# Side-wise stores, spread spans, a split last piece and an earlier first-token split in a time-warped mixture-of-experts kernel

## The chip, the core and the metric

The kernel runs on one core of a Trainium2 chip. Its engines are TensorE (PE; its weight loads are PEld), VectorE (DVE), ScalarE (ACT), GpSimd (POOL) and SyncE (SP), which here only issues DMAs and waits. The metric is device time in microseconds (us) of one execution. Three timed runs of the kernel before gave 808.74, 810.91 and 812.13 us.

## The reference

Inputs are `x` and `ctx` of 4 batches, 512 tokens and 256 features. First each batch of `ctx` is aligned to the layer-normed `x` by dynamic time warping, then a mixture of 16 experts with a shared expert is added.

```python
def _align_one(small, large):                 # ctx, layernorm(x) of one batch
    D = _pairwise_euclidean(small, large)     # 512 x 512
    R = _dtw_cost(D)                          # R[i,j] = D[i,j] + min(up, left, diagonal)
    i_idx, j_idx, valid = _backtrack(R, T_small, T_large)
    return zeros.at[j_idx].add(small[i_idx] * valid)
x = x + tanh(g_xattn[0]) * xattn(ctx, layernorm(x))
h = layernorm(x)
scores = sigmoid(h @ gate_w.T); topk_score, topk_ids = top_k(scores.T, 256)   # per expert
eo = silu(xin @ gw.T + gb) * (xin @ up_w.T + up_b); eo = eo @ down_w.T + down_b
out = zeros.at[topk_ids].add(eo * topk_score)          # 16 experts, 256 tokens each
shared = (silu(h @ sh_gate.T) * (h @ sh_up.T)) @ sh_down.T
x = x + tanh(g_ffn[0]) * (out + shared)
```

## The kernel before, in words

The program is a row of blocks. At the end of a block all five engines wait for the slowest; within one, each engine runs its instructions in the order they are written, and semaphores pass work between them. No planner decides anything: the order of the code is the order on each engine.

1. `prepare_distances`. Each batch's cost matrix is halved into two sides of 256 rows (from the start and from the end), which are walked at the same time; 8 half matrices (4 batches, 2 sides) by 16 column blocks make the 128 partitions. Rows come in four quarters q of 64 rows. For each batch b of quarter 0, DVE ends a square root in tile `root` (`refine`, L88), SP stores it to the DRAM tensor `distances` (`store_distances`, L99), waits until it has landed, and loads the first 16 rows of those lanes back skewed into `dist` (`load_distances`, L106). Then comes the next batch.
2. `accumulate_costs`. DVE walks 286 steps t: a minimum (L461), a scan (L469) and a shuffle (L453) for each. Rows reach it in pieces of 16 by L106 through four buffers. Quarters 1 to 3 are rooted in between, from steps 30, 92 and 156 (`REFINE`), and stored by four L99 each, whose landing SP awaits before it issues the load of the quarter's first piece, needed at steps 64, 128 and 192. Behind the walk PE compares each piece (L622 to L627), ACT marks the left and diagonal steps (`mark_left` L690, L698, `mark_diag` L705), and DVE turns the marks of a run of pieces into exits (`exits`, L480 to L495). The last run needs the marks of the last piece, which has 14 rows. DVE has the joining of the sides (`cross`) to do meanwhile.
3. `trace_path`. DVE follows the path; beside it ACT and PE split the first expert's weights and the context `C` into high and low parts (L810 to L825).
4. `align`. `span` holds each column's first and last row. For batch 0, PE spreads it over all partitions (L1078); for batches 1 to 3 it goes through DRAM (SP, tile `spanD`). ACT (`begin`, L910) and DVE (`draw`, L999) draw the path matrix, PE multiplies it with `C_parts` (`gather`, L1049), DVE updates `X` (L1006) and its statistics, ACT normalizes (L915, L920), PE transposes (`turn`, L1063), ACT evicts (`turned`, L926, L930), and PE scores (`rate`, L1071).
5. `route`. DVE finds each expert's threshold by 30 rounds of bisection and builds the token lists, with the shared expert on PE, ACT and DVE in between. POOL gathers the first expert's tokens into `xg0` (L1104). The block's end waits for the last stores of `sout`.
6. `run_experts`. Each expert's tokens are transposed (PE L1448) and split into high and low parts (ACT L1499, DVE L1539), then go through up and gate (L1459) and down (L1466), DVE makes `so` (L1562, L1565), and POOL adds it to the output by two indirect DMAs (L1432). POOL awaits the last ones at the end.

Of the kernel before, what the change touches and what calls it, by code (L numbers as in the profile page):

```python
# [12 lines left out]
P = 128  # L13
# [7 lines left out]
NK = 16  # L21
# [8 lines left out]
PIECES = -(-STEPS // PIECE)  # L30
# [65 lines left out]
def store_distances(engine, h, q, b, stored):  # L96

    rows = distance_rows(h, b * SIDES, (q + 1) * ROWS - 1, [[NK * LANE, SIDES], [PITCH, ROWS]])
    engine.dma_start(rows, h["root"][:, b, :]).then_inc(stored, 16)  # L99


def load_distances(engine, h, i, n, lanes, landed):

    skewed = bass.AP(h["dd"].tensor, h["dd"].offset + (BEHIND - (i * PIECE + n - 1)) * PITCH + lanes.start * LANE,
# [4 lines left out]
def prepare_distances(nc, h):  # L109
# [3 lines left out]
    with ctx:  # L113
# [32 lines left out]
        def _(sp):  # L146
# [11 lines left out]
            for b in range(B):  # L158
                sp.wait_ge(newton, 3 * (b + 1))
                store_distances(sp, h, 0, b, h["stored"][b])  # L160
                if b < B - 1:
                    sp.wait_ge(h["stored"][b], 16)
                    load_distances(sp, h, 0, PIECE, slice(b * SIDES * NK, (b + 1) * SIDES * NK), h["dist_in"][0])
# [208 lines left out]
def accumulate_costs(nc, h):  # L372

    ctx = ExitStack()
    with ctx:
# [34 lines left out]
        length = lambda q: min(PIECE, STEPS - q * PIECE)  # L410
        run_of = lambda q: next(c for c, (a, n) in enumerate(RUNS) if a <= q * PIECE < a + n)
        pieces_to = lambda c: -(-(RUNS[c][0] + RUNS[c][1]) // PIECE)
# [3 lines left out]
        def _(sp):  # L416
            sp.wait_ge(h["stored"][B - 1], 16)
            load_distances(sp, h, 0, PIECE, slice((B - 1) * SIDES * NK, P), dist_in[0])
            for i in range(1, PIECES):
                q = i * PIECE // ROWS  # L420
                if 0 < q < Q and i * PIECE % ROWS == 0:
# [3 lines left out]
                    sp.wait_ge(stored[q], 16 * B)  # L425
                if i >= DBUFS:
                    sp.wait_ge(chain, scanned(PIECE * (i - DBUFS + 1) - 1))
# [19 lines left out]
        def _(dve):  # L447
# [15 lines left out]
            def row(t):  # L463

                i, u = t // PIECE, t % PIECE
# [32 lines left out]
            def correct(q, x):  # L498
# [3 lines left out]
                if step == 0:  # L502
                    dve.wait_ge(y_ready, B * (q - 1) + b + 1)
                    if q > 1:
                        dve.wait_ge(stored[q - 1], 16 * B)
                    else:
                        dve.wait_ge(h["stored"][b], 16)
# [101 lines left out]
        def _(pe):  # L609
            def compare(q):  # L610

                n, lo, out = length(q), q * PIECE % RING, pair[q % 2]
                turned = lambda i: out[:, i, 0:n * W].rearrange("p (w t) -> p t w", w=W)
                before, here, least = rows[:, lo:lo + n, :], rows[:, lo + 1:lo + 1 + n, :], upper[:, lo:lo + n, 1:ROW]
                pe.wait_ge(chain, scanned(q * PIECE + n - 1))
                if q and lo == 0:
                    pe.wait_ge(wrapped, q * PIECE // RING)
                if q >= 2:
                    pe.wait_ge(n_evac, q - 1)
                late = q * PIECE >= HALF  # L620
                for i, (one, two) in enumerate(((least, here[:, :, 0:W]), (before[:, :, 1:W + 1], before[:, :, 0:W]))):
                    nc.tensor.matmul(turned(i), ident[:, :], one, start=True, stop=False)  # L622
                    last = nc.tensor.matmul(turned(i), minus[:, :], two, start=False, stop=not late)  # L623
                    if late:
                        pe.wait_ge(numbered, 1)
                        s = q * PIECE - HALF
# [4 lines left out]
            def lean(q):  # L631

                n, c, out = length(q), run_of(q), pair[q % 2][:, 0, 0:length(q) * W]
                at = q * PIECE - RUNS[c][0]
# [4 lines left out]
            def left_at(q):  # L639

                n, c, out = length(q), run_of(q), pair[q % 2][:, 1, 0:length(q) * W]
                t = q * PIECE
# [22 lines left out]
            for q in range(PIECES):  # L665
                compare(q)
                if q:
                    left_at(q - 1)
                lean(q)
                if q in LATER:  # L670
                    distances(*LATER[q])
            left_at(PIECES - 1)

        @block.scalar
        def _(act):
# [9 lines left out]
            def mark_left(q):  # L685

                n, c = length(q), run_of(q)
                at = q * PIECE - RUNS[c][0]
# [12 lines left out]
            def mark_diag(q):  # L701
                n, c = length(q), run_of(q)
                at = q * PIECE - RUNS[c][0]
# [4 lines left out]
            def left_at(q):  # L708
                n, t = length(q), q * PIECE
# [984 lines left out]
```

## Time and profile before

| | us |
|---|---|
| median of three timed runs (808.74 to 812.13) | 810.91 |
| the profiled execution's own time | 816.67 |
| its span, first to last instruction | 815.0 |
| busy: PE, DVE, ACT, POOL | 638.7, 607.9, 351.3, 102.4 |
| mean granted TensorE clock | 0.892 |

The profile is of one execution. Its times start at the first instruction. A row of the timeline has the start, the duration, the engine, the line, the operation with what it writes and reads, how often it stands there in a row and, in brackets, how long the engine had been idle and what ended that. SPq and POOLq are the sequencers that issue DMAs. PEclk is the TensorE clock that was granted, as a share of 2.4 GHz; it has two levels, 1.00 and 0.50. Since blocks follow one another, a microsecond that the last engine of a block saves is a microsecond of the whole, unless another engine of that block is late by then.

### The profile page before, as it was taken

The page shows a single profiled execution, that of the slowest core. Times are in us where ns is not written, and L with a number is a line of the kernel's source. Part 1 is how long each engine was busy: PE and PEld are TensorE (multiplying, and loading weights), DVE is VectorE, ACT ScalarE, POOL GpSimd, SP SyncE. Part 2 cuts the span into 40 slices and gives each one's busy share as a digit, 9 for nine tenths or more (in the row PEclk, how much of TensorE's full clock was granted, in tenths as well). Part 3 has the DMA queues.
Part 4 walks back from the last instruction along what each step waited for, and adds up shares of the span by engine and source line. Part 5 has one row for each costly group of instructions (what it writes and reads, how often), then busy time and mean ns, then how long its engine had stood idle before and what let it go on. Part 6 is the DMA issues. An engine that isn't in the chain of part 4 may idle for free. (4 is left out here: it accounts for less than half of the span.)

```text
span 815.0 us, 10924 instructions
## 1 busy us (share of the span) xinstructions
PE 638.7 (78%) x3514; PEld 480.3 (59%) x3514; DVE 607.9 (75%) x2418; ACT 351.3 (43%) x565; POOL 102.4 (13%) x112
## 2 busy tenths in 40 slices
PE   5349866775556406877899896999999999999993
PEld 3235423332222103466466456999999999999993
DVE  7419969898899689776477831787887888788771
ACT  5514434431222107454301001666666665666650
POOL 3000000000000000100000011033332222223321
PEclk9858988987788657887999998999999999999997
DMA  7022141503300035010620013366665555666311
GB/s 255 28 46 32 49 55 38 66 16 70 42 1 0 0 122 221 17 62 1 193 85 27 13 40 130 143 227 229 219 205 201 189 189 189 201 224 229 108 21 19
DMA packets 65768, 85.59 MB, mean 105 GB/s; under 512 B 42190, under 2 KB 54606, under 8 KB 59182
## 3 DMA queue, kind: packets, MB, share of 16 engines
q1 hardware_dynamic: 59566, 76.23, 28.5%
q0 software_dynamic: 6144, 8.65, 5.5%
q8 instruction: 28, 0.46, 0.2%
q14 instruction: 30, 0.25, 0.1%
HBM read 71.16 MB, written 13.71 MB: 104 GB/s over the span
## 5 line engine op out<-in xcount | busy, mean ns | idle before, releaser
L1459 PE MATMUL ups<-xgT,wt 128*128 128x256 f32 x768 | 118.8, 291 | 4.8 <-DVE xgT L1539 1.4
L1459 PE MATMUL gps<-xgT,wt 128*128 128x256 f32 x768 | 113.6, 284 | 0.0
L1459 PEld LDWEIGHTS ups<-xgT,wt 128*128 128x128 f32 x768 | 101.7, 193 | 13.0 <-DVE xgT L1539 6.0
L1506 ACT ACTIVATE silE<-gps,bT 128x256 f32<-128x256 f32 x128 | 60.8, 475 | 107.7 <-PE gps L1459 107.7
L1459 PEld LDWEIGHTS gps<-xgT,wt 128*128 128x128 f32 x768 | 101.9, 192 | 0.0
L1466 PE MATMUL ops<-wt,hidE 128*128 128x256 f32 x768 | 97.8, 284 | 0.0
L1547 DVE SCALAR_TENSOR_TENSOR hidden_full<-ups,bT,silE 128x256 f32<-128x256 f32 x128 | 61.6, 481 | 43.9 <-ACT silE L1506 41.5
L469 DVE TENSOR_TENSOR_SCAN rows<-upper,entry_ring,dist 128x33 f32<-128x33 f32 x286 | 79.9, 279 | 19.0 <-DMA dist<-distances 14.0
L1466 PEld LDWEIGHTS ops<-wt,hidE 128*128 128x128 f32 x768 | 93.7, 190 | 0.0
L1432 POOL DMA_INDIRECT out_x<-so,ids x32 | 55.8, 1745 | 208.6 <-DVE so L1565 203.7
L1534 DVE TENSOR_TENSOR wt<-wn,wt 128x1024 fp32r<-128x1024 f32 x48 | 58.0, 1221 | 10.7 <-ACT wt L1495 10.7
L690 ACT ACTIVATE signs<-pair 128x1024 f16<-128x1024 f32 (+1 forms) x18 | 18.3, 1018 | 110.3 <-PE pair L623 95.8
L622 PE MATMUL pair<-upper,ident 128*128 128x512 f32 (+1 forms) x36 | 28.9, 897 | 42.7 <-DVE rows L469 42.4
L1317 PE MATMUL pR<-HT,swT 128*128 128x512 f32 x128 | 62.2, 620 | 0.0
L1534 DVE TENSOR_TENSOR wt<-raw,wt 128x1024 fp32r<-128x1024 f32 x42 | 50.7, 1221 | 9.4 <-ACT wt L1495 9.4
L461 DVE TENSOR_TENSOR upper<-rows 128x32 f32<-128x32 f32 x286 | 55.2, 193 | 0.5
L1104 POOL DMA_INDIRECT xg<-token_rows,ids x32 | 34.3, 1072 | 166.2 <-DVE ids L1302 137.7
L1495 ACT ACTIVATE wt<-wn 128x1024 fp32r<-128x1024 f32 x48 | 49.6, 1049 | 0.0
L623 PE MATMUL pair<-rows,minus_one 128*128 128x512 f32 (+1 forms) x72 | 46.6, 736 | 0.0
L1197 ACT ACTIVATE sil<-pR 128x512 f32<-128x512 f32 x16 | 9.6, 597 | 85.8 <-PE pR L1317 85.8
L1552 DVE TENSOR_TENSOR hidE<-hidden_full,hidE 128x512 fp32r<-128x512 f32 x64 | 43.7, 682 | 0.8 <-ACT hidE L1510 0.7
L810 PE MATMUL pC<-wn,ident 128*128 128x512 f32 x24 | 14.6, 694 | 37.6 <-ACT wt L820 34.2
(289 smaller groups left out, 1062.5 us busy)
## 6 DMA issues: line engine op xcount, KB each, us to landing
wn<-w_experts SPq DMA_DIRECT2D x27, 1024.0 KB, 7.5
raw<-w_experts SPq DMA_DIRECT2D x21, 1024.0 KB, 7.1
distances<-root SPq DMA_DIRECT2D x16, 256.0 KB
dist<-distances SPq DMA_DIRECT2D x16, 256.0 KB, 5.0
X<-x SPq DMA_DIRECT2D x4, 512.0 KB, 6.9
C<-in_C SPq DMA_DIRECT2D x1, 2048.0 KB, 14.0
token_rows<-wn SPq DMA_DIRECT2D x1, 2048.0 KB, 8.2
out_x<-sout SPq DMA_DIRECT2D x8, 256.0 KB, 2.1
```

Of the source, the lines that this page charges most:

```text
L461: nc.vector.tensor_tensor(out=upper[:, t % RING, 1:ROW], in0=prev[:, 0:W], in1=prev[:, 1:W + 1], op=ALU.min).then_inc(chain, 1)
L469: nc.vector.tensor_tensor_scan(out=rows[:, slot(t), :], data0=upper[:, t % RING, :], data1=dist[:, i % DBUFS, length(i) - 1 - u, :], initi ...
L623: last = nc.tensor.matmul(turned(i), minus[:, :], two, start=False, stop=not late)
L1317: last = nc.tensor.matmul(bank[2 * v + m % 2][:, :], swT[:, v, kc, ft * P:(ft + 1) * P], HT[:, kc, tg * 512:(tg + 1) * 512], start=(kc == ...
L1432: nc.gpsimd.indirect_dma_start(out=out[:, :], out_offset=bass.IndirectOffsetOnAxis(ap=ids[:, E_ * f + e:E_ * f + e + 1], axis=0), in_=so[: ...
L1459: last = nc.tensor.matmul(ps[ft % 2][:, :], wt[k][:, w, at:at + P], xgT[k][:, x, kc * CAP:(kc + 1) * CAP], start=(kc == 0 and i == 0), sto ...
L1466: last = nc.tensor.matmul(ops[f][:, :], hid[:, x, ft, f * P:(f + 1) * P], wt[k][:, w, at:at + D], start=(ft == 0 and i == 0), stop=(ft == ...
L1495: nc.scalar.activation(wt[e % 2][:, 0, piece(i)], raw[e % 2][:, piece(i)], ACT.Copy).then_inc(w_high, 1)
L1506: nc.scalar.activation(sil[:, ft % 2, :], gps[ft % 2][:, :], ACT.Silu, bias=bT[:, 1, n:n + 1]).then_inc(s_ready, 1)
L1534: nc.vector.tensor_tensor(out=wt[e % 2][:, 1, piece(i)], in0=raw[e % 2][:, piece(i)], in1=wt[e % 2][:, 0, piece(i)].bitcast(F32), op=ALU.s ...
L1547: nc.vector.scalar_tensor_tensor(out=full[:, ft // 2 % 2, units(ft)], in0=ups[ft % 2][:, :], scalar=bT[:, 0, n:n + 1], in1=sil[:, ft % 2, ...
L1552: nc.vector.tensor_tensor(out=hid[:, 1, 2 * pair:2 * pair + 2, :], in0=full[:, pair % 2, :].rearrange("p (t c) -> p t c", t=2), in1=hid[:, ...
```

## The change

- Each `store_distances` is two DMAs, one for each side, with 64 rows of 2 KB each.
- The last piece of 14 rows becomes one of 8 and one of 6. PE compares the last one ahead of the `lean` of the one before.
- In `trace_path` ACT runs one more small operation whose function is that of the later `inverse`.
- In `align` batch 1's spans are spread by PE too; only batches 2 and 3 go through DRAM. PE's and ACT's orders of `turn`, `rate`, `gather(3)`, `turned` and `normalize` are changed.
- In `route` the first expert's tokens are transposed and split beside the shared expert, and the block ends without waiting for the `sout` stores. `so` and `sout` are one buffer now, and DVE and POOL wait for those stores in `run_experts`.
- The last expert's down projection makes its two halves one after the other, POOL waits for each half of `so` apart, and SP awaits the last scatters.

```diff
+START = (*range(0, STEPS - 6, PIECE), STEPS - 6, STEPS)
+PIECES = len(START) - 1
...
 def store_distances(engine, h, q, b, stored):
-    rows = distance_rows(h, b * SIDES, (q + 1) * ROWS - 1, [[NK * LANE, SIDES], [PITCH, ROWS]])
-    engine.dma_start(rows, h["root"][:, b, :]).then_inc(stored, 16)
+    for side in range(SIDES):
+        rows = distance_rows(h, b * SIDES + side, (q + 1) * ROWS - 1, [[PITCH, ROWS]])
+        engine.dma_start(rows, h["root"][side * ROWS:(side + 1) * ROWS, b, :]).then_inc(stored, 16)
...
-            for q in range(PIECES):
+            for q in range(PIECES - 1):
                 compare(q)
                 if q:
                     left_at(q - 1)
+                if q == PIECES - 2:
+                    compare(q + 1)
                 lean(q)
                 if q in LATER:
                     distances(*LATER[q])
+            left_at(PIECES - 2)
+            lean(PIECES - 1)
             left_at(PIECES - 1)
...
             nc.scalar.activation(h["tg"][:, :], h["g"][:, :], ACT.Tanh)
+            nc.scalar.activation(h["warm"][:, :], h["ident"][:, 0:2], ACT.Abs_reciprocal_sqrt, bias=1.0)
...
-        where = lambda s, b, side: span[:, s, b, side, :] if b else bank[B + SIDES * side + s][:, :]
+        SPREAD = 2
+        where = lambda s, b, side: span[:, s, b, side, :] if b >= SPREAD else bank[B * b + SIDES * side + s][:, :]
...
             begin(3)
             inverse(0)
             normalize(0)
+            turned(0)
             inverse(1)
             normalize(1)
-            turned(0)
             inverse(2)
+            turned(1)
             normalize(2)
-            turned(1)
...
             gather(3, range(0, 2))
             pe.wait_ge(g_Te, 1)
             rate(0)
+            gather(3, range(2, ST))
             turn(1)
-            gather(3, range(2, ST))
             rate(1)
             turn(2)
+            turn(3)
             rate(2)
-            turn(3)
             rate(3)
...
-            for i in range(2):
-                sp.wait_ge(so_out[i], 16 * B)
             sp.wait_ge(w1_in, 48)
...
+            act.wait_ge(x_T, 1)
+            nc.scalar.activation(xgT[:, 0, :], bank[5][:, :], ACT.Copy).then_inc(x_high, 1)
...
-            make(REST)
+            make(REST[:-2])
+            pe.wait_ge(x0_in, 32)
+            pe.wait_ge(c_ready, 1)
+            for t in range(4):
+                last = nc.tensor.transpose(bank[5][:, t * P:(t + 1) * P], h["xg0"][:, t % 2, (t // 2) * P:(t // 2 + 1) * P], ident[:, :])
+            last.then_inc(x_T, 1)
+            make(REST[-2:])
...
+            for k in range(2):
+                sp.wait_ge(scattered[k], 32 * (E_ // 2))
...
-                pool.wait_ge(o_ready, 2 * (e + 1))
...
                 for f in range(2):
+                    pool.wait_ge(o_ready, 2 * e + f + 1)
...
-            for k in range(2):
-                pool.wait_ge(scattered[k], 32 * (E_ // 2))
...
+                else:
                     for f in range(2):
-                        for ft in (2 * pair, 2 * pair + 1):
-                            last = down(e, f, ft)
-                    if pair == 1 and e + 1 < E_:
-                        tokens(e + 1)
-                last.then_inc(o_done, 1)
+                        for pair in range(FT // 2):
+                            pe.wait_ge(h_low, e * (FT // 2) + pair + 1)
+                            for ft in (2 * pair, 2 * pair + 1):
+                                last = down(e, f, ft)
+                        last.then_inc(o_done, 1)
```

On SP, in the first block, this is the stretch with quarter 0's stores and the loads behind them; before:

```order
L156 DMA CT<-in_CT 128x3072
L99 DMA distances<-root 2x64x512
L106 DMA dist<-distances 32x16x32
L99 DMA distances<-root 2x64x512
L106 DMA dist<-distances 32x16x32
```

and now:

```order
L158 DMA CT<-in_CT 128x3072
L101 DMA distances<-root 64x512 x2
L108 DMA dist<-distances 32x16x32
L101 DMA distances<-root 64x512 x2
L108 DMA dist<-distances 32x16x32
```

The order stays; what was one DMA of shape 2x64x512 is two of 64x512. On ACT, the end of `align`, from the first normalization on (`sdR` is the inverse, `wn<-X` the normalization, `HT` the eviction); before:

```order
L915 ACTIVATE sdR<-sdR 128x4
L920 ACTIVATE wn<-X,sdR 128x256 x4
L915 ACTIVATE sdR<-sdR 128x4
L920 ACTIVATE wn<-X,sdR 128x256 x4
L926 ACTIVATE HT<-aD 128x512 x2
L915 ACTIVATE sdR<-sdR 128x4
L920 ACTIVATE wn<-X,sdR 128x256 x4
L926 ACTIVATE HT<-aD 128x512 x2
```

and now:

```order
L930 ACTIVATE wn<-X,sdR 128x256 x4
L936 ACTIVATE HT<-aD 128x512 x2
L925 ACTIVATE sdR<-sdR 128x4
L930 ACTIVATE wn<-X,sdR 128x256 x4
L925 ACTIVATE sdR<-sdR 128x4
L936 ACTIVATE HT<-aD 128x512 x2
L930 ACTIVATE wn<-X,sdR 128x256 x4
```

Each eviction of `HT` has moved up, the first ahead of the second inverse. On PE, the end of `route` and the start of `run_experts`; before:

```order
L1317 MATMUL pR<-HT,swT 128x512 x8
L1330 MATMUL pR<-sdT,hid 128x256 x16
L1113 UNCONDITIONAL_BRANCH
L1441 UNCONDITIONAL_BRANCH
L1448 MATMUL trE<-ident,xg 128x128 x4
L1459 MATMUL ups<-xgT,wt 128x256 x6
```

and now:

```order
L1329 MATMUL pR<-HT,swT 128x512 x8
L1384 MATMUL pR<-ident,xg 128x128 x4
L1342 MATMUL pR<-sdT,hid 128x256 x16
L1122 UNCONDITIONAL_BRANCH
L1461 UNCONDITIONAL_BRANCH
L1479 MATMUL ups<-xgT,wt 128x256 x6
```

The four transposes of the first tokens have moved from behind the block's end (the branches) to ahead of the shared expert's last down projections.

## Rows read from the trace of the kernel before

**Rows 1.** Timeline around quarter 0's stores: the first, the last, and what follows.
```profile
25.43 0.60 SPq L99 DMA_DIRECT2D distances<-root  x1
33.56 0.69 DVE L88 SCALAR_TENSOR_TENSOR root<-y,root 128x512 f32<-128x512 f32 x1
...
50.48 0.48 SPq L99 DMA_DIRECT2D distances<-root  x1
55.07 0.20 DVE L461 TENSOR_TENSOR upper<-rows 128x32 f32<-128x32 f32 x1
58.40 3.77 SPq L106 DMA_DIRECT2D dist<-distances  x4
60.56 0.29 DVE L469 TENSOR_TENSOR_SCAN rows<-upper,entry_ring,dist 128x33 f32<-128x33 f32 x1 [5.30 <-DMA dist<-distances]
```
**Rows 2.** Windows: PE, PEld, DVE, ACT, POOL busy, PEclk, DMA share, GB/s.
```profile
33.80:41.80 8.00, 0.00 (x0) 0.00 (x0) 0.45 (x1) 0.00 (x0) 0.00 (x0) 0.57 0.16 41
499.40:500.50 1.10, 0.00 (x0) 0.00 (x0) 0.00 (x0) 0.00 (x0) 0.00 (x0) 1.00 0.70 238
```
**Rows 3.** Page, DMA issues: count, KB each, median us to landing.
```profile
out_x<-sout SPq DMA_DIRECT2D x8, 256.0 KB, 2.1
```
**Rows 4.** The scans' idle time (L469): us, times; and SP around quarter 1.
```profile
  DMA dist<-distances: 14.0, 4
...
79.75 9.71 SPq L99 DMA_DIRECT2D distances<-root  x4
103.59 4.85 SPq L106 DMA_DIRECT2D dist<-distances  x4
```
**Rows 5.** Timeline, the walk's end.
```profile
264.78 1.86 PE L622 MATMUL pair<-upper,ident 128*128 128x448 f32 x2 [2.70 <-DVE rows L469]
274.58 0.24 DVE L480 COPY into<-into 128x31 f16<-128x31 f16 x1 [4.91 <-ACT points L705]
```
**Rows 6.** Timeline, `trace_path`: a table load, and the last of ACT and DVE.
```profile
318.13 1.28 ACT L822 ACT_TABLE_LOAD   x1
337.95 1.23 DVE L793 TENSOR_TENSOR alone<-span,own 128x1024 f16<-128x1024 f16 x1
337.97 0.60 ACT L825 ACTIVATE C_parts<-pC 128x512 fp32r<-128x512 f32 x1 [0.49 <-PE pC L811]
```
**Rows 7.** Timeline, `align`.
```profile
340.97 2.73 DVE L999 SCALAR_TENSOR_TENSOR path<-aD,row_id,begun 128x512 fp32r<-128x512 f32 x4 [1.79 <-ACT begun L910]
342.43 7.00 PE L1049 MATMUL aD<-C_parts,path 128*128 128x256 f32 x30 [0.15 <-DVE path L999]
349.62 2.74 DVE L999 SCALAR_TENSOR_TENSOR path<-spanD,row_id,begun 128x512 fp32r<-128x512 f16 x4 [5.93 <-ACT begun L910]
373.67 3.75 PE L1071 MATMUL aD<-HT,wn 128*128 128x256 f32 x8 [3.84 <-ACT HT L926]
391.66 0.38 ACT L957 ACTIVATE score<-aD 128x256 f32<-128x256 f32 x1
```
**Rows 8.** Timeline, `route`'s end and the first experts on PE.
```profile
490.63 7.17 PE L1330 MATMUL pR<-sdT,hid 128*128 128x256 f32 x32 [1.41 <-DVE hid L1212]
503.31 1.65 PE L1459 MATMUL ups<-xgT,wt 128*128 128x256 f32 x6 [1.41 <-DVE xgT L1539]
524.52 0.98 PE L1459 MATMUL ups<-xgT,wt 128*128 128x256 f32 x6
543.09 0.98 PE L1459 MATMUL ups<-xgT,wt 128*128 128x256 f32 x6
```
**Rows 9.** Window as rows 2, the experts' start.
```profile
503.30:509.40 6.10, 6.09 (x28) 6.09 (x29) 0.54 (x2) 0.95 (x2) 2.99 (x3) 0.50 0.90 327
```
**Rows 10.** The tail; its last row is POOL's in the answer on line L1374 (ns, start).
```profile
802.31 0.72 DVE L1565 TENSOR_SCALAR so<-tmpE,xg,tg 128x256 f32<-128x256 f32 x2
805.67 1.55 POOL L1432 DMA_INDIRECT out_x<-so,ids  x1 [0.30 <-issue]
...
L1374 POOLq DRAIN  x1: 5109/5109/5109, 809.6 to 809.6; - x1
```

More of the change, by code:

```diff
@@ L463, in row @@
             def row(t):
-                i, u = t // PIECE, t % PIECE
+                i = next(q for q in range(PIECES) if t < START[q + 1])
+                u = t - START[i]
                 if u == 0:
@@ L880, in _ @@
             sp.wait_ge(span_out, 16)
-            for b in range(1, B):
+            for b in range(SPREAD, B):
                 sv = h["spans"][:, b * SIDES:(b + 1) * SIDES, :]
@@ L884, in _ @@
                              bass.AP(sv.tensor, sv.offset, [[0, P], [BD * S, 2], [1, SIDES * S]])).then_inc(span_in[b], 16)
-            for b in range(1, B):
+            for b in range(SPREAD, B):
                 sp.wait_ge(span_in[b], 16)
@@ L1074, in rate @@
                     last.then_inc(s_done, 1)
-            for side in range(SIDES):
+            for bd in range(SPREAD * SIDES):
                 for s in range(2):
-                    last = nc.tensor.matmul(bank[B + SIDES * side + s][:, :], h["select"][:, side:side + 1].to_broadcast([P, P]),
+                    last = nc.tensor.matmul(bank[2 * bd + s][:, :], h["select"][:, bd:bd + 1].to_broadcast([P, P]),
                                             h["alone"][:, s, :, :].rearrange("p k w -> p (k w)"), start=True, stop=True)
@@ L1426, in _ @@
                 gather_tokens(nc, h, e, xg[e % 3], x_in[e % 3])
+            for i in range(2):
+                pool.wait_ge(h["so_out"][i], 16 * B)
             for e in range(E_):
-                pool.wait_ge(o_ready, 2 * (e + 1))
                 if e:
@@ L1607, in build @@
         left = lambda stack, name, shape, dt=F32: stack.enter_context(nc.sbuf_tensor(name, shape, dt, side="left"))
+        h["sout"], h["xgT0"] = sb("sout", [P, 2, 2 * D]), sb("xgT0", [P, 2, KC * CAP], F32R)
+        h["so_out"] = [ctx.enter_context(nc.semaphore(f"so_out{i}")) for i in range(2)]
         h["xg0"], h["bT"] = sb("xg0", [P, 2, HROW]), sb("bT", [P, 2, E_ * FT])[:, :, :]
@@ L1611, in build @@
                 h["span"], h["alone"], h["select"] = left(shared, "span", [P, 2, W], F16), left(shared, "alone", [P, 2, NK, W], F16), left(shared, "select", [P, BD], F16)
-                h["g"] = left(shared, "g", [P, 2])
+                h["g"], h["warm"] = left(shared, "g", [P, 2]), left(shared, "warmC", [P, 2])
                 with ExitStack() as walk:
```

98 lines of the change are left out of this document (53 added, 45 removed).

## The prediction

> **What bounds the kernel now.** I read the page first: no engine is full (PE busy 638.7 of 815.0 us, DVE 607.9), so the question goes block by block. Then I read the timeline of each block for the rows with idle time in brackets, and for each the releaser and what stood behind it; then SyncE's rows around the stores; last the windows, for the DMA share and the granted clock. The reader is to see five places where the engine that ends a block waits. DVE's first scan starts at 60.56 although the last square root of quarter 0 ends at 33.56 + 0.69 = 34.25: four stores in series stand between [rows 1]. The scans wait again for DMAs, 14.0 us in 4 waits, the first of 5.30 included [rows 4]. At the walk's end DVE waits 4.91 us for marks [rows 5]. In `align` it waits 5.93 us for batch 1's spans [rows 7]. PE is idle most of 497.80 to 503.31, between the shared expert and the first expert [rows 8]. From there PE bounds the experts, 543.09 - 524.52 = 18.6 us each, and nothing of the change touches the ones in the middle.
>
> **Quarter 0's stores.** The last store is issued at 50.48 and has landed at 58.40, 7.9 us for 256 KB; the first is issued at 25.43, so the four with the loads between them take 33.0 us [rows 1]. While one runs, the DMA share is 0.16, that is 2.6 of 16 engines, at 41 GB/s. A store of the same size from `sout` has a share of 0.70 at 238 GB/s [rows 2] and lands in 2.1 us [rows 3]. The old store's outermost dimension is the 2 sides; the new ones and that of `sout` have 64 or 128 rows there. So I give a pair of halves 0.5 us for the second issue (an issue takes 0.48) and 2.1 to land, 2.6 in all. The ends are 2.1 and the old 7.9. Now the roots set the pace: the last is there at 34.25, the store before it may hold SP till about 34.8, it lands at 37.4, and the load behind it takes the 58.40 to 60.56 of before, 2.2: 39.6. The other condition is the block's end: DVE's first operation of the walk ends at 55.27, 4.8 behind the issue at 50.48 [rows 1]. With the second issue this is 34.8 + 0.5 + 4.8 = 40.1, and it is what is late next. I take 40.5: a gain of 20.0, between 0 and 20.8.
>
> The Trainium skill speaks against this edit: "DMA: Bandwidth & Descriptors", Rules for kernel authors, says of two transfers to disjoint partition halves not to bother, since both run on the same 16 engines, and to use one of 128 partitions. By that the term would be 0, the first rival below. Its section on why a DMA increments its semaphore by 16 says that a DMA uses the largest number up to 16 that divides the outermost dimension of both sides, so 2 before and 16 now. With 2 engines the first rule's ground is missing; the trace agrees with the second, by the share of 0.16.
>
> **Quarters 1 to 3.** Four stores issued from 79.75 to 89.46 have landed by 103.59 [rows 4], 24 us for four in the queue. The last half should now land near 89.5 + 0.5 + 2.1 = 92.1, 11.5 us earlier. The three later waits are 14.0 - 5.3 = 8.7 us together, so none of them can outlast that; I take all 8.7. SP issues 8 DMAs for 4, 2 us more, spread over the roots. What comes next is the marks: DVE runs up to 10 us nearer behind PE and ACT, and if they are late for the exits or for the later roots, part of the 8.7 comes back. Ends: 3 and 8.7.
>
> **The last piece.** Behind the last scan PE compares 14 rows from 264.78, and DVE goes on at 274.58; of these 9.8 us it waits 4.91, so its own work ends at 269.67 [rows 5]. The compare ends before ACT's marks and takes about 6.8 of the 9.8. Of 14 rows 6 are left behind the scan, so 6/14 of 6.8, 2.9 us; about 1 us must be added, as the bank must first be evicted, and some 2.5 to 3 for ACT's marks, which now stand in line behind those of the 8 rows. That gives 264.8 + 1 + 2.9 + 2.7 = 271.4, and at full clock 270.2. I take a gain of 3.5; ends 1.5 and 4.9, the whole wait.
>
> **The warm operation.** ACT gets a table load, 1.28 us, and an operation of 0.2 ahead of its evictions, which alternate with PE's matmuls, so the delay reaches its last one: 338.57 + 1.5 = 340.05. DVE ends at 339.18 [rows 6]. The block gets 0.9 us longer (ends 0 and 1.5). In `align` a load of the same kind goes.
>
> **`align`.** DVE's draw of batch 1 starts at 349.62. Without the trip through DRAM it follows batch 0's, which ends at 340.97 + 2.73 = 343.70, as soon as ACT's first begun row is there, 0.7 later: 344.4, a gain of 5.2. The table load held DVE up by some 0.4 more. Hidden costs: four more spreading matmuls and a wait for two path tiles put the first gather back by 0.7 us; it takes 7.0 us for 30 matmuls [rows 7] and would end near 349.8, and DVE first wants its result at 350.2, behind its constants. Uncovered it would cost those 0.7. Batch 2's spans are now first in the DRAM queue and should land when batch 1's did. From the new order: PE waited 3.84 us until 373.67 for the first eviction of `HT` [rows 7], which is now ahead of the second normalization, and each `turn` and `rate` behind it moves up; the block ends on this chain of `turn`, eviction, `rate`, and the score at 391.66. I take 2.9 of the 3.84, since DVE's statistics are next. The sum is 8.5, its ends 4 (PE at the low clock throughout) and 10.5.
>
> **`route` and the first expert.** The shared expert's last matmul ends at 490.63 + 7.17 = 497.80, the first expert's starts at 503.31 [rows 8]. What stays between is DVE's last eviction (0.8), SP's issue (0.4) and the block's end (0.4): 499.4, a gain of 3.9. The transposes fit into PE's 1.41 us of idle time ahead of 490.63, ACT's and DVE's halves of the split beside the down projection; nobody waits behind them. Then the clock: it is 0.50 from 503.30 to 509.40 [rows 9], after that idle stretch, and the first expert takes 524.52 - 503.31 = 21.2 us where the second takes 18.6 [rows 8]. With 1.6 us of idle time, like the 1.41, I expect the high clock and 2.6 us more; ends 0 and 3.
>
> **The tail.** `so` is ready at 803.03. With one half of `tmpE` made early and POOL going on the first half of `so`, it starts 0.65 us earlier. SP's waiting for the landing instead of POOL lets POOL's DRAIN of 5.11 us start behind the last issue, at 805.67 + 1.55 = 807.2, not at 809.6 [rows 10]: 2.2 us, or 0 if the DRAIN itself waits for the landing.
>
> **The sum.** 20.0 + 8.7 + 3.5 - 0.9 + 8.5 + 3.9 + 2.6 + 0.65 + 2.2 = 49.2 us. From the profiled execution's 816.67 this is 767.5. That execution lies 5.8 above the median of 810.91; taken from the median, the forecast is 762.
>
> **Rivals.**
> - *The stores don't get faster* (4%): two halves share the same few engines, or the time is that of the write itself. For it: it is the same data. Against it: the `sout` store. Then 20.0 and 8.7 are missing: 790.
> - *Slower: the halves run one after the other, each as long as the old store* (2%). For it: both stand in one queue. The price is 7.9 us in each of four stores in quarter 0, 31.6, and up to 24 more behind each later quarter, 72: 811 - 20.5 + 104 = 894. It decides from the point where a pair takes 1.3 us more than the old 7.9, as 16 such pairs then eat the other terms' 20.5. The 2.1 us speak against it.
> - *The low clock stays* (20%) at the walk's end, in `align` and at the first expert: 1.2, 3.5 and 2.6 us are missing, 769. For it: PE still has idle stretches ahead of all three. Against it: they are shorter.
> - *The marks bound the walk* (12%): DVE waits for PE and ACT instead of the DMAs, 5 to 8 of the 8.7 come back: 769.
>
> The forecast itself has 61%, and 1% is left for no visible change. A change within 0.5%, 4 us, could not be told from none here. Faster has 0.97 (the forecast, the first, third and fourth rival), same 0.01, slower 0.02. The terms' best ends give 756; both clock and marks against me give 775. The range is 756 to 775.
>
> **What would show it.** The new profile should show: DMA shares far above 0.16 while the stores run, the first scan near 40.5, and no scan waiting for `dist` later on; the wait ahead of L480 at the walk's end near 1 us; the end of `trace_path` on ACT; `align` some 8 us shorter; the first expert's matmul 1.6 us behind the shared expert's last, at clock 1.00; and POOL's DRAIN starting at its last issue. A store that still takes over 5 us would make the forecast wrong at its root, as would a new wait for marks of several us.

## The result, and the profile after

The changed kernel takes 769.14 us (median of 4 runs, 768.24 to 770.73) against 810.31 us before: a ratio of 0.948, with a 95% interval of 0.945 to 0.951, so 41.2 us less. The time is inside the range of the forecast, 7.1 us above its point of 762. The sum of the steps was 49.2 us.

The page's head and two of its lines, of the kernel after (the DMA line has count, KB each, median us to landing):

```profile
span 767.3 us, 10983 instructions
...
PEclk9877999979878568999999999999999999999998
...
distances<-root SPq DMA_DIRECT2D x32, 128.0 KB, 2.4
```

Each block ends when the last of the five engines has drained, so the ends of the DRAINs cut a trace into blocks. The table has the lengths in us. The kernel before stands in it twice: as profiled for the forecast (816.67 us), and in a second profile (811.88 us) of the first experiment, whose time is near the timed median.

| block | before | before, second profile | after |
|---|---|---|---|
| distances of quarter 0 | 50.9 | 50.8 | 37.0 |
| walk | 246.3 | 243.8 | 231.1 |
| `trace_path` | 41.4 | 42.3 | 44.5 |
| `align` | 52.9 | 52.2 | 41.4 |
| `route` | 108.9 | 107.2 | 105.5 |
| experts | 313.7 | 313.0 | 307.0 |

The five blocks that the change was to shorten are shorter; `trace_path` is 2 to 3 us longer. The rows, stage by stage, all of the kernel after:

SyncE (timeline: start, duration, line, idle time in brackets) around the last store of quarter 0, and DVE's first scan:

```profile
35.99 1.14 SPq L101 DMA_DIRECT2D distances<-root  x2
38.95 4.25 SPq L108 DMA_DIRECT2D dist<-distances  x4
42.58 0.28 DVE L472 TENSOR_TENSOR_SCAN rows<-upper,entry_ring,dist 128x33 f32<-128x33 f32 x1 [1.24 <-DMA dist<-distances]
```

A pair of stores takes 2.95 us from issue to the load behind it, where the old one took 7.9 [rows 1], and the first scan starts at 42.58, not at 60.56. The bracket says that it is still a DMA that is waited for, but for 1.24 us only, and in the whole walk it is the only such wait, where there were 14.0 us before [rows 4].

The window of that last store (PE, PEld, DVE, ACT, POOL busy, PEclk, DMA share, GB/s):

```profile
35.99:38.90 2.91, 0.00 (x0) 0.00 (x0) 0.53 (x2) 1.11 (x2) 1.10 (x10) 0.50 0.55 113
```

The share is 0.55, against 0.16 before [rows 2].

The walk's end, PE, then ACT, then DVE:

```profile
240.53 0.56 PE L625 MATMUL pair<-upper,ident 128*128 128x192 f32 x2 [0.86 <-ACT N L718]
242.69 0.31 PE L640 MATMUL pair<-points,pick 128*128 128x256 f16 x1
243.04 0.47 ACT L712 ACTIVATE points<-pair,half 128x256 f16<-128x256 f32 x1 [2.65 <-PE pair L640]
244.90 0.42 ACT L712 ACTIVATE points<-pair,half 128x192 f16<-128x192 f32 x1 [0.24 <-PE pair L640]
245.35 0.23 DVE L483 COPY into<-into 128x31 f16<-128x31 f16 x1 [3.07 <-ACT points L712]
```

DVE still waits 3.07 us, where about 1 was forecast. The third row tells why: ACT waited 2.65 us for the `lean` of the eight rows, which the program issues behind the compare of the six, and that compare could not start before an eviction (first row): it starts 3.2 us behind the last scan, which ends at 237.34, where the working had 1.

`trace_path`: ACT, PE, and the last of ACT and DVE:

```profile
290.06 0.20 ACT L829 ACTIVATE tg<-g 128x2 f32<-128x2 f32 x1
290.27 1.28 ACT L830 ACT_TABLE_LOAD   x1
291.56 0.20 ACT L830 ACTIVATE warmC<-ident 128x2 f32<-128x2 f32 x1
294.91 0.60 ACT L833 ACTIVATE wt<-pC 128x512 fp32r<-128x512 f32 x1 [1.19 <-PE pC L818]
292.40 2.05 PE L817 MATMUL pC<-wn,ident 128*128 128x512 f32 x2 [5.84 <-ACT wt L833]
293.45 1.42 PE L818 MATMUL pC<-wt,minus 128*128 128x512 f32 x1
312.48 0.60 ACT L833 ACTIVATE C_parts<-pC 128x512 fp32r<-128x512 f32 x1 [0.49 <-PE pC L818]
308.74 1.23 DVE L800 TENSOR_TENSOR alone<-span,own 128x1024 f16<-128x1024 f16 x1
```

The load and the operation put ACT back by 1.5 us as forecast. PE is idle for 5.84 us instead of 3.40, and then its pairs take 2.05 and its singles 1.42 us, where they take 1.02 and 0.80 at the high clock; by the block's end ACT has lost 2.2 us more against the profile of the forecast, and 0.7 more against the second profile of before, which has some low clock of its own in this place. ACT ends at 313.08 and DVE at 309.97: the block ends 3.1 us behind DVE.

`align`, DVE's first two draws, and the first expert on PE behind the shared expert:

```profile
314.88 2.73 DVE L1009 SCALAR_TENSOR_TENSOR path<-aD,row_id,begun 128x512 fp32r<-128x512 f32 x4 [4.91 <-ACT begun L920]
318.36 0.75 DVE L1009 SCALAR_TENSOR_TENSOR path<-aD,row_id,begun 128x512 fp32r<-128x512 f32 x1 [0.76 <-ACT begun L920]
...
451.42 7.17 PE L1342 MATMUL pR<-sdT,hid 128*128 128x256 f32 x32 [0.97 <-DVE hid L1220]
460.26 0.95 PE L1479 MATMUL ups<-xgT,wt 128*128 128x256 f32 x6 [1.67 <-PEq L1122]
```

The wait of 5.93 us in front of batch 1's draw [rows 7] is now 0.76, and of the 5.5 us between the shared expert and the first expert [rows 8] 1.67 are left. The experts' start has the high clock from its first matmul (window, columns as above), where it was 0.50 [rows 9]:

```profile
460.20:466.30 6.10, 6.04 (x50) 6.07 (x51) 1.87 (x4) 1.95 (x5) 4.05 (x4) 1.00 0.85 229
```

### The profile page after: what moved, and what is told of

Its sections match the earlier page's. It is cut to its first block and busy times, and to the rows that moved or that the text cites. A ratio compares the mean times of both kernels' runs of the same rounds, so it can differ in the third digit from the quotient of the medians.

```text
span 767.3 us, 10983 instructions
## 1 busy us (share of the span) xinstructions
PE 625.4 (82%) x3533; PEld 472.8 (62%) x3533; DVE 608.2 (79%) x2418; ACT 351.8 (46%) x570; POOL 106.4 (14%) x112
## 5 line engine op out<-in xcount | busy, mean ns | idle before, releaser
L1454 POOL DMA_INDIRECT out_x<-sout,ids x32 | 59.9, 1873 | 200.2 <-DVE sout L1593 195.3
L697 ACT ACTIVATE signs<-pair 128x1024 f16<-128x1024 f32 (+2 forms) x19 | 18.5, 973 | 91.3 <-PE pair L626 81.9
L625 PE MATMUL pair<-upper,ident 128*128 128x512 f32 (+2 forms) x38 | 27.4, 811 | 32.4 <-DVE rows L472 31.2
L626 PE MATMUL pair<-rows,minus_one 128*128 128x512 f32 (+2 forms) x76 | 44.5, 673 | 0.0
```

Source lines behind the costliest of these rows:

```text
L1454: nc.gpsimd.indirect_dma_start(out=out[:, :], out_offset=bass.IndirectOffsetOnAxis(ap=ids[:, E_ * f + e:E_ * f + e + 1], axis=0), in_=so[: ...
```

## The experiments

Every ratio is to the kernel before, run beside it on the same chip. The median of before was 809.7, 810.8 and 812.5 us on the three chips of the experiments, so a difference of one or two microseconds between two experiments is read from their traces and not from their medians.

**1. The kernel before, once more**, to learn what the 5.8 us were by which its profiled execution lay above the median. Nothing is edited.

> The kernel before, profiled and timed once more. Its profiled execution took 816.67 us, the median of its timed ones is 810.3; the sum of the forecast was made in the first and taken off the second. Theory A: the 6 us belong to that one execution (some stretch of it ran at the lower TensorE clock); a second profile then takes 809 to 813 us, and the 6 us are found in one or two blocks, at a lower granted clock than here. Theory B: profiling this kernel costs 6 us each time; the second profile then takes 816 to 817 again, with the same block lengths (50.9, 246.4, 41.4, 52.9, 108.9, 313.7). The timed median is 810 by both.

Measured: 811.08 us (12 runs), ratio 1.001 [0.999, 1.003]; the profiled execution 811.88. Theory A: the 4.8 us between the two profiles are 2.5 in the walk, 1.7 in `route`, 0.6 in `align`, 0.7 in the experts and 0.2 in the first block, less 0.9 in `trace_path`. The instructions are the same; the granted clock differs. At the walk's end, the first row from the profile of the forecast, then two of the second profile:

```profile
264.70:274.60 9.90, 8.29 (x16) 2.86 (x16) 4.39 (x24) 2.67 (x4) 0.00 (x0) 0.71 0.00 1
```

```profile
264.70:271.90 7.20, 5.63 (x17) 1.86 (x16) 4.43 (x24) 3.35 (x5) 0.00 (x0) 1.00 0.00 1
271.88 0.23 DVE L480 COPY into<-into 128x31 f16<-128x31 f16 x1 [2.17 <-ACT points L705]
```

At clock 1.00 the wait for the last marks is 2.17 us, at 0.71 it was 4.91 [rows 5]. More than half of the wait that the last-piece step was sized on belonged to one execution.

**2. The stores by side alone**, put into the kernel before.

```diff
-    rows = distance_rows(h, b * SIDES, (q + 1) * ROWS - 1, [[NK * LANE, SIDES], [PITCH, ROWS]])
-    engine.dma_start(rows, h["root"][:, b, :]).then_inc(stored, 16)
+    for side in range(SIDES):
+        rows = distance_rows(h, b * SIDES + side, (q + 1) * ROWS - 1, [[PITCH, ROWS]])
+        engine.dma_start(rows, h["root"][side * ROWS:(side + 1) * ROWS, b, :]).then_inc(stored, 16)
```

> The kernel before with the stores of root by side alone (two DMAs of 64 partitions for one of 128; the waits count them). Theory A: the stores carry the largest part: the first scan at 42 to 43 us instead of 60.6 (18 us), and the three later waits of the scans for their DMAs go (8.7 us, of which the marks may take back 2), so 784 to 787 us against 810.3. Theory B: the first scan moves, but what the later quarters save is paid back by waits for marks on DVE: 792 us. Theory C: the gain of the whole change comes from the other parts: 810.

Measured: 782.8 us, ratio 0.966 [0.964, 0.969]: 27 us less, a little more than theory A said. The first scan starts at 42.48. From there to DVE's last operation ahead of the final marks it is 199.4 us against 209.4, so the later quarters give 10.0, more than the 8.7 of the scans' own waits; the marks took nothing back. On the contrary, the wait for the marks of the second run of pieces went from 1.90 us (at 220.19 in the second profile of before) to 0.47 (at 192.42).

**3. The stores undone in the changed kernel** (the diff of 2 backwards).

> The changed kernel with the stores as before (one DMA of both sides), all else kept. Theory A: the parts add up, so it loses what the stores gave, 25 us: 792 to 796 us. Theory B: with the walk faster at its end and the blocks behind it cheaper, the stores matter less here than in the kernel before: 785. Theory C: no loss, 769.

Measured: 796.1 us, ratio 0.983 [0.980, 0.985]: 27.0 us above the changed kernel. The stores give the same 27 us with and without the rest; the parts add up.

**4. Two stores, cut by columns**, so that each still has the two sides outermost.

```diff
+    for side in range(SIDES):
+        rows = bass.AP(h["dd"].tensor, h["dd"].offset + (BEHIND - (q + 1) * ROWS + 1) * PITCH + b * SIDES * NK * LANE + side * (S // 2),
+                       [[NK * LANE, 2], [PITCH, ROWS], [1, S // 2]])
+        engine.dma_start(rows, h["root"][:, b, side * (S // 2):(side + 1) * (S // 2)]).then_inc(stored, 16)
```

> The kernel before with two DMAs for each store as in the change, but cut by columns and not by side: each carries both sides, so the outermost dimension stays 2, with 256 of 512 columns, 128 KB as in the change. Theory A, the outermost dimension decides how many engines a store gets: the DMA share while a store runs stays near 0.16, a pair takes 7 to 10 us, the first scan stays at 59 to 66 us, and the kernel takes 808 to 830 us against 810. Theory B, two smaller DMAs are what helps: shares as with the stores by side, the first scan at 42.5, 783 us.

Measured: 814.67 us, ratio 1.005 [1.003, 1.007]. SyncE around the last pair, and its window:

```profile
51.16 1.02 SPq L101 DMA_DIRECT2D distances<-root  x2
59.09 2.31 SPq L108 DMA_DIRECT2D dist<-distances  x3
```

```profile
51.20:59.00 7.80, 4.86 (x18) 4.25 (x19) 2.85 (x12) 3.12 (x4) 1.70 (x13) 0.50 0.17 44
```

The number of DMAs, their 128 KB and the bytes are those of the change; the share is 0.17 and the pair takes 7.93 us, as the single store did. That two DMAs run instead of one gives nothing; what gives 27 us is the outermost dimension, 64 instead of 2. (A row here is 1 KB, not 2. A gain from two DMAs that the shorter rows just ate up is not excluded by the time alone; against it speaks the share, which stayed that of the old store.)

**5. Without the warm operation.**

```diff
-            nc.scalar.activation(h["warm"][:, :], h["ident"][:, 0:2], ACT.Abs_reciprocal_sqrt, bias=1.0)
```

> The changed kernel without the warm operation in trace_path. Theory A: ACT's evictions start 1.5 us earlier, PE's idle stretch ahead of them is 4.3 us or less and PE keeps or regains the high clock, so the block ends on DVE again: trace_path 41.2 to 41.5 us instead of 44.5; in align the table load comes back and costs DVE 0.4 to 1.3 us: 766 to 768 us against 769.1. Theory B: the low clock comes without it too, and the block gets 1.5 us shorter only: 768. Theory C: the table load costs as much in align as it saves here: 769.

Measured: 767.4 us (764.4 to 771.6), ratio 0.946 [0.944, 0.949]; the difference to the changed kernel, 1.7 us, is too small for these intervals. The profile is clearer: `trace_path` takes 43.6 us, not 41.3. ACT starts its evictions 1.5 us earlier in the block, PE's idle stretch is 4.48 us, and the low clock comes all the same:

```profile
292.42 2.04 PE L817 MATMUL pC<-wn,ident 128*128 128x512 f32 x2 [4.48 <-ACT wt L832]
```

That is theory B. `align` is 0.5 us longer, as the table load is back. So of the 2.2 us by which `trace_path` grew from the second profile of before, 0.9 went with the operation and 1.3 stayed without it. Whether the operation has a part in these 1.3 is open: in the five profiles without it PE's idle stretch is 3.4 to 4.5 us and the block takes 41.4 to 43.6 us, in the six that have it in this place 5.2 to 6.0 and 43.9 to 44.8.

**6. The last 14 rows in one piece again.**

```diff
-START = (*range(0, STEPS - 6, PIECE), STEPS - 6, STEPS)
+START = (*range(0, STEPS, PIECE), STEPS)
...
-            for q in range(PIECES - 1):
+            for q in range(PIECES):
                 compare(q)
                 if q:
                     left_at(q - 1)
-                if q == PIECES - 2:
-                    compare(q + 1)
                 lean(q)
```

> The changed kernel with the walk's last 14 rows marked in one piece again. Theory A: at the high clock the split costs more than it saves, since lean of the 8 rows now stands behind the compare of the 6, and that one behind an eviction; DVE's last wait for the marks is 2.2 us, as in the kernel before at the high clock, instead of 3.1 to 4.1 in the three profiles with the split: 0.9 to 2 us faster than the changed kernel, 767 to 768. Theory B, that of the forecast: the split gives 3.5 us, so 772 to 773 without it, and a last wait of over 5 us.

Measured: 769.02 us, ratio 0.948 [0.946, 0.950], the changed kernel's own. DVE's last wait is again 2.17 us:

```profile
244.36 0.24 DVE L483 COPY into<-into 128x31 f16<-128x31 f16 x1 [2.17 <-ACT points L708]
```

The walk is 0.7 us shorter than with the split, which this time alone could not tell; its `route` ran at a lower clock for its first 20 us and gave 1.5 us back. The first row is of this run, the second of the kernel after:

```profile
354.00:374.00 20.00, 19.22 (x52) 9.68 (x52) 11.53 (x55) 3.46 (x5) 0.00 (x0) 0.83 0.79 270
```

```profile
354.00:374.00 20.00, 18.58 (x60) 9.54 (x60) 13.51 (x64) 4.57 (x8) 0.00 (x0) 1.00 0.79 270
```

The forecast's 3.5 us are excluded: without the split nothing got slower.

**7. Batch 1's spans through DRAM again** (`SPREAD = 1`), the new order kept.

> The changed kernel with batch 1's spans through DRAM again, the other reordering of align kept. Theory A: draw of batch 1 waits for them again and align gets 5.2 us longer (41.4 to 46.6), so 774 us against 769.1, and the other 5 to 6 us of the block's gain are those of the new order. Theory B: the later work of the block has slack that takes it up, 2 us or less: 770 to 771. Theory C: nearly all of the block's 10.8 us comes from the spans: 778 and more.

Measured: 772.46 us (768.7 to 775.4), ratio 0.953 [0.950, 0.955]: 3.3 us more; `align` takes 43.9 us in the profile, 2.5 more, between theories A and B. Batch 1's draw starts 8.05 us into the block, against 5.24 with the change and 10.4 in both profiles of before. The missing part is not slack but the trip itself: the store of the spans had landed 1.57 us after its issue here. In the 13 profiles of this study it takes either 1.6 us (seven of them) or 3.1 to 3.7 (six), the longer time in both profiles of the kernel before. With the longer trip, as there, the draw would start those 5.2 us later; no run with the new order had it so.

**8. The old order in `align`**, the spans from TensorE kept.

```diff
             normalize(0)
-            turned(0)
             inverse(1)
             normalize(1)
+            turned(0)
             inverse(2)
...
             rate(0)
-            gather(3, range(2, ST))
             turn(1)
+            gather(3, range(2, ST))
             rate(1)
```

> The changed kernel with the order of align's turns, normalizations and ratings as before, batch 1's spans still from TensorE. Theory A: the block's gain of 10.8 us is 5.2 from the spans and the rest from the order, so align takes 41.4 + 5.2 = 46.6 us here, and the kernel 774 to 775. Theory B, the forecast's sizes: the order gives 2.9: align 44.3, 772. Theory C: with the spans early the order gives less than 1 us.

Measured: 775.57 us, ratio 0.955 [0.951, 0.958]. `align` takes 45.7 us, 4.3 more than with the new order: nearer to theory A. Its profiled execution is 5.9 us longer than the changed kernel's; the walk is 2.4 longer, 1.1 of them in the last wait, which was 4.1 us here with no edit near it, and the first block 0.7 shorter.

**9. GpSimd waits for the last scatters again.**

```diff
+            for k in range(2):
+                pool.wait_ge(scattered[k], 32 * (E_ // 2))
```

> The changed kernel with GpSimd, not SyncE, waiting for the last scatters to land. Theory A: GpSimd's DRAIN takes 5.1 us from the moment it starts, so it starts 2.3 us later, behind the landing, and the experts' block gets 2.2 to 2.4 us longer: 309.4 us instead of 307.04, and 771.4 in all. Theory B: the DRAIN waits for the landing itself and is short behind it, as the one of route is with 0.2 us: no difference, 307.0 and 769.

Measured: 769.51 us, ratio 0.947 [0.944, 0.951]; the experts' block takes 309.5 us, where six profiles of the changed kernel and its relatives have 307.04 to 307.10. GpSimd's DRAIN, the first row of the kernel after, the second of this one (ns, start):

```profile
L1392 POOLq DRAIN  x1: 8207/8207/8207, 758.8 to 758.8; - x1
```

```profile
L1392 POOLq DRAIN  x1: 5116/5116/5116, 764.4 to 764.4; - x1
```

After, it begins once the last issue is queued and ends at 767.04, 5.1 us behind that issue's end at 761.91, and so lies over the landing; here it begins behind the landing and takes 5.1 us from there. Theory A in the trace, by 2.5 us. The timed medians do not show it (0.4 us more, with intervals of 0.3% each): that part of the verdict stays with the trace.

**10. Four edits that the trace of the changed kernel suggests.** The tables and `tanh` ahead of the wait for the weights; banks of their own for the last two pieces, and a new order of their marks; each of quarter 0's stores ahead of the load of the one before; the last expert's first half scaled early.

```diff
-            act.wait_ge(w_in, 48)
+            act.wait_ge(g_in, 32)
+            nc.scalar.activation(h["tg"][:, :], h["g"][:, :], ACT.Tanh)
+            nc.scalar.activation(h["warm"][:, :], h["ident"][:, 0:2], ACT.Abs_reciprocal_sqrt, bias=1.0)
+            act.wait_ge(w_in, 48)
...
+        pair_of = lambda q: pair[q % 2] if q < PIECES - 2 else pair[q - PIECES + 4]
...
+            mark_left(PIECES - 1)
+            mark_diag(PIECES - 2)
+            mark_diag(PIECES - 1)
+            left_at(PIECES - 2)
             left_at(PIECES - 1)
...
-                if b < B - 1:
-                    sp.wait_ge(h["stored"][b], 16 * SIDES)
+                if b:
+                    sp.wait_ge(h["stored"][b - 1], 16 * SIDES)
```

> The changed kernel with four edits that its trace suggests. First, tanh and the warm operation stand ahead of the wait for the weights in trace_path, the two gains loaded first: PE has no idle stretch of 5.8 us there, the block ends on DVE, 41.2 instead of 44.5 us (3.1 less). Second, the last two pieces of the walk have banks of their own, and ACT and PE mark them in a new order: DVE's last wait of 3.1 us goes (up to 3.1 less; rival: marks are late by 1 to 2 us still). Third, SyncE issues each store of quarter 0 ahead of the load of the one before: the first scan 0.9 us earlier. Fourth, the last expert's first half is scaled ahead of the second half's bias: the last scatter is issued 1.8 us earlier. If all hold: 8.9 us less, 760 us. Rival: the low clock comes back in other places, as it moves with PE's idle stretches, and takes a third of it: 763.

Measured: **760.14 us**, ratio 0.938 [0.936, 0.941], 9.0 us less than the changed kernel (8.3 between the two profiled executions). By block against it: the first 1.4 us shorter, the walk 2.7, `trace_path` 2.3, the experts 1.8. DVE's last wait for marks, and PE ahead of the evictions:

```profile
241.26 0.23 DVE L484 COPY into<-into 128x31 f16<-128x31 f16 x1 [1.75 <-ACT points L715]
...
286.65 0.67 PE L825 MATMUL pC<-wn,ident 128*128 128x512 f32 x1 [3.03 <-ACT wt L841]
```

The first scan starts at 40.01, 2.6 us earlier, of which 0.7 is this execution's (its first store is issued at 25.39, not 26.10), and with no wait for a DMA; the marks go from 3.07 to 1.75, so that edit gives 1.3 of its 3.1. `trace_path` still ends on ACT, since the low clock comes behind the 3.03 us too.

**11. The same, with ACT's high and low parts interleaved**, so that PE has no idle stretch in `trace_path`.

```diff
+            AHEAD = 2
+            for m in range(len(HIGHS) + AHEAD):
+                if m < len(HIGHS):
...
+                if m >= AHEAD:
+                    for n in (2 * (m - AHEAD), 2 * (m - AHEAD) + 1):
```

> The four edits of the run before, and ACT's high parts in trace_path cast two ahead of the low parts they belong to, not all before: PE has no idle stretch of 3.0 us and the low clock does not come back inside the block. Theory A: ACT ends by 303, the block ends on DVE, whose work takes 41.1 us: trace_path 41.4 instead of 42.2, and 0.8 us less in all, 759.3 us. Rival: ACT's longer occupation by PE's pace makes its end no earlier: 760.1, as before.

Measured: 761.31 us (759.1 to 764.6), ratio 0.937 [0.933, 0.941]: not to be told from 10. `trace_path` is 41.4 us and ends on DVE, as theory A said, but PE is now done 4.4 us before the block's end, the clock is 0.55 over the first 6.9 us of `align` (1.00 in 10), and `align` (42.4) and `route` (107.1) are 1.1 and 1.7 us longer, with no instruction of theirs changed. In the profiles the 0.8 us were given back behind the block. For `route` no cause in the edit is shown: its length moves by as much between other profiles.

## Why the prediction was right, and where its steps missed

The sum of 49.2 us, made against one profiled execution, is set here against the difference of the changed kernel's profile to the second profile of before, 42.9 us (811.88 - 769.03):

| step | forecast | measured |
|---|---|---|
| quarter 0's stores | -20.0 | -17.7 |
| quarters 1 to 3 | -8.7 | -9.8 |
| the last piece | -3.5 | +0.9 |
| the warm operation, `trace_path` | +0.9 | +2.2 |
| `align` | -8.5 | -10.8 |
| the first expert's start | -3.9 | -4.3 |
| the first expert at the high clock | -2.6 | -1.4 |
| the tail | -2.9 | -2.5 |
| the later experts | 0 | +0.4 |

**Quarter 0's stores** were rightly read: few engines before, by experiment 4 because of the outermost dimension. The 2.6 engines that the prediction worked out from 0.16 have the end of a small load in them. In a stretch of the kernel before in which the store runs alone the share is 0.12, that of 2 engines of 16:

```profile
44.00:50.00 6.00, 0.00 (x0) 0.00 (x0) 0.00 (x0) 0.00 (x0) 0.00 (x0) 0.50 0.12 41
```

The forecast's chain was: last store issued by 34.8, landed 37.4, load landed 39.6, the block's end next at 40.1. Measured were 35.99, 38.95 and 42.56. The pace was named (the roots) but is set by the loop, too: SyncE does not issue the last store before it has issued the load of the one before, 1.1 us after the root is there; a pair takes 2.95 us, not 2.6. The largest miss is the load behind it: it was entered with the 2.2 us of before and took 3.6, and the first scan waited for it. Why is open; in experiment 10 the same load took 2.0 us, no scan waited, and the first one started at 40.01, where the forecast's other condition had it. The edit of experiment 10 gave 1.9 us here. The rule of the Trainium skill ("DMA: Bandwidth & Descriptors", Rules for kernel authors) that two transfers to disjoint partition halves are not worth it would have made this 0: the runs say 27 us with the later quarters. The section of the same page of the Trainium skill on why a DMA increments its semaphore by 16 is what decides here, and the column cut, at a share of 0.17, agrees with it.

**The last piece** is the step that failed, in sign. Two of its numbers were wrong. The wait of 4.91 us that it was to shorten is 2.17 at the high clock (experiment 1), and the split was not priced as a chain: the eviction ahead of the second compare, the `lean` behind it and ACT's second set of marks follow one another, which the prediction had down as "some 2.5 to 3". They last from 240.53 to 245.32, 4.8 us, and the 7.1 us from the last scan to the marks in one piece became 8.0. In one piece at the high clock the last wait is 2.2 us in all four profiles (experiments 1, 2, 4 and 6). With the split at the high clock it is 3.1 in three (after, experiments 7 and 9) and 4.1 in two (5 and 8): there the split never won. At a lower clock there is one profile of each kind, 4.91 us in one piece at 0.71 and 4.39 with the split at 0.77 (experiment 3), so what it is worth there is open.

**The warm operation**'s own 1.5 us were right, and the 0.9 that were to be left of them in the block are what experiment 5 gives back. What was missed is TensorE's clock: the price was taken from ACT's rows in a profile in which PE kept the high clock behind its 3.40 us of idle time, and in the second profile of before it already did not. Of the 1.3 us that the forecast did not have, experiment 5 shows that they come without the operation too.

**`align`** is 2.3 us better than forecast. The spans were read as 5.2; DVE's draw does start 5.2 us earlier in the block than in both profiles of before, with their trip of over 3 us through DRAM, but how much of that reaches the block's end was measured for the trip of 1.6 us alone (2.5 of 2.8). The order gives 4.3, where 2.9 had been taken as DVE's statistics were believed to be next; with the table load's 0.5 this is at most 10.0. The rest was not separated; the block's later half runs at a higher clock than before, which speaks for it (two windows from it, the first row of the second profile of before, the second of after):

```profile
365.00:375.00 10.00, 5.58 (x20) 4.59 (x20) 8.94 (x37) 5.14 (x12) 0.00 (x0) 0.67 0.01 2
```

```profile
340.00:355.00 15.00, 11.20 (x67) 8.96 (x65) 7.97 (x37) 10.23 (x21) 0.00 (x0) 1.00 0.00 1
```

The working of the first gather has a slip without effect: 342.43 + 7.00 + 0.7 is 350.1, not 349.8; the gather was still in time, as DVE's draw of batch 2 did not wait.

**The clock at the first expert** was sized from 21.2 against 18.6 us; in the second profile of before the first expert took 19.95. The term measured a low stretch of one execution, as the last piece's did. These two, 2.7 and 1.3 us, stand in the 4.8 by which the two profiles of before differ.

**From the sum to the median.** Here the working was inconsistent: it noted that the profiled execution lay 5.8 us above the median, and still took its sum in full off the median. Part of the 5.8 was low clock in the very waits that the steps removed, and a median that does not have them cannot lose them. The steps measured against a typical execution sum to 43; the timed difference is 41.2. Some of the nearness is luck: `align` gave 2.3 us more than was summed, half of the 4.4 that the last piece failed to give, and in the tail one term's miss was in part made up by the other.

**The tail** has the forecast's size, 2.5 of 2.85, but not its two terms. The DRAIN gives all of it: experiment 9 takes 2.5 us back by that edit alone (the working's own rows say 809.6 - 807.2 = 2.4, where 2.2 was entered). The 0.65 from making the last expert's output in halves came to nothing. POOL's last issue ends 5.0 us behind PE's last matmul instead of 5.6, but PE itself needs 0.6 us more for the last expert in this order (18.27 instead of 17.69), so from the last expert's start to the end of that issue it is 23.3 us both before and after:

```profile
760.36 1.55 POOL L1454 DMA_INDIRECT out_x<-sout,ids  x1 [0.30 <-issue]
```

Of the rivals, the first two are excluded by experiments 2 to 4. The third, the low clock, occurred in none of its three places at a price in the profile of after; it cost some 1.3 us in `trace_path`, which it had not named. The fourth did not occur: no new wait for marks arose in the middle of the walk; the one that there is was 1.90 us before (second profile) and is 0.65 now.

## What to carry to other kernels

Look at the DMA share while a single transfer runs: 0.12 with nothing beside it says that the transfer uses 2 engines of 16, and then, as in this case, its outermost dimension, not its bytes or its count, is the thing to change. Before a wait is entered in a sum, look at the granted clock in its window; a wait at half clock is partly the clock's, and a second profile of the kernel before tells how much. When an operation is added to an engine that feeds TensorE, look at TensorE's idle time and its clock behind it as well, in more than one profile: the block grew by 2.2 us where the operation's own price was 0.9, and where one idle stretch was closed (experiment 11), the low clock came at the start of the next block. When one edit has two parts, check each against its own rows: the tail's sum was right with one of its two terms at zero.

## What the runs showed of the hardware

- The same instructions ran with different clock patterns from one profile to the next: `route` of the changed kernel and its variants took 105.4 to 105.5 us in five profiles and 106.9 to 107.1 in four, one stretch of 20 us at 0.83 standing for the difference in the two that were compared.
- GpSimd's DRAIN takes 5.1 us behind the last scatter, whether it has landed or not (ending 5.1 behind the last issue in one case, starting behind the landing in the other). Behind the two gathers of `route` it is otherwise: 0.23 us before, where their landing had been waited for, and 4.23 us after, where it had not; this one ends at 445.35, 0.1 us behind the last gather's landing. Why the DRAIN behind the scatters outlasts their landing is open.
- A store of the spans of some KB landed in either 1.6 us or 3.1 to 3.7, seven and six of 13 profiles, with nothing in between; what decides it was not found. The longer time stands in all four profiles with the `align` of the kernel before, and in two of the nine with the changed one.
- A switch of ACT's tables in the middle of its work costs the 1.28 us of the load and next to nothing around it: 290.06 + 0.20 to 290.27, and 290.27 + 1.28 to 291.56.
